# Reordering the end of the light stage, its search's logarithm, and the attention loop's transposes

**Profile.** How to read it: one execution, slowest core, us unless ns; L and a number is a source line. 1 busy time by engine, 2 the same in 40 slices (tenths; PEclk the granted TensorE clock), 3 DMA queues, 4 the chain that set the end, 5 groups by cost and what they waited for, 6 DMA issues and landing times. The chain is left out here.

```text
span 866.0 us, 13219 instructions
## 1 busy us (share of the span) xinstructions
PE 681.3 (79%) x4168; PEld 604.3 (70%) x4168; DVE 645.8 (75%) x1552; ACT 472.6 (55%) x868; POOL 360.8 (42%) x287
## 2 busy tenths in 40 slices
PE   3999888938854999955989999998934794599992
PEld 2788777826744999954768777786733684499992
DVE  5568998588943598874549999999978885457843
ACT  4434333228852555532677898887552794255560
POOL 4832442029611545533154346533333951055442
PEclk9999999968886999996998999999975887699997
DMA  9101000003220112111000000000000312013334
GB/s 344 71 18 55 0 0 0 1 0 122 74 86 25 62 62 85 67 56 36 1 0 2 1 2 0 0 0 1 1 0 1 137 59 92 19 61 116 117 122 145
DMA packets 28608, 44.17 MB, mean 51 GB/s; under 512 B 2304, under 2 KB 23296, under 8 KB 27920
## 3 DMA queue, kind: packets, MB, share of 16 engines
q1 hardware_dynamic: 25344, 35.16, 11.8%
q0 software_dynamic: 3072, 8.39, 2.9%
q10 hardware_dynamic: 144, 0.02, 0.0%
HBM read 26.76 MB, written 16.81 MB: 50 GB/s over the span
## 5 line engine op out<-in xcount | busy, mean ns | idle before, releaser
L1246 ACT ACTIVATE h_gh<-h_hid,g_vec 128x256 fp32r<-128x256 f32 x128 | 61.1, 477 | 93.4 <-PE h_hid L87 93.4
L1290 DVE TENSOR_TENSOR h_gl<-h_hid,h_gh 128x512 fp32r<-128x512 f32 x64 | 44.1, 689 | 52.2 <-ACT h_hid L1247 41.9
L954 DVE SCALAR_TENSOR_TENSOR k_ind<-l_exp,l_u,l_kth 8x512 f32<-8x512 f32 x100 | 73.9, 739 | 4.8 <-ACT l_exp L906 1.3
L87 PE MATMUL h_hid<-h_yg_h,g_w_h 128*128 128x256 f32 x256 | 75.2, 294 | 2.8 <-DVE h_yg_l L1282 2.8
L1784 POOL TENSOR_TENSOR h_si<-h_si,h_xc 128x512 f32<-128x512 f32 x21 | 34.9, 1681 | 100.3 <-ACT h_si L1582 100.3
L87 PE MATMUL h_acc<-g_w_h,h_gh 128*128 128x256 f32 x256 | 72.3, 282 | 2.1 <-DVE h_gl L1290 2.1
L87 PE MATMUL h_hid<-h_yg_h,g_w_l 128*128 128x256 f32 x256 | 73.7, 288 | 0.0
L87 PE MATMUL h_hid<-h_yg_l,g_w_h 128*128 128x256 f32 x256 | 73.6, 287 | 0.0
L87 PE MATMUL h_acc<-g_w_l,h_gh 128*128 128x256 f32 x256 | 72.1, 282 | 0.0
L87 PE MATMUL h_acc<-g_w_h,h_gl 128*128 128x256 f32 x256 | 72.1, 282 | 0.0
L1127 POOL DMA_INDIRECT k_y<-tokens,k_to_gather x32 | 35.1, 1095 | 83.2 <-DVE k_to_gather L1117 43.8
(11 more groups left out here) (327 smaller groups left out, 2358.4 us busy)
## 6 DMA issues: line engine op xcount, KB each, us to landing
tokens<-k_y SPq DMA_DIRECT2D x16, 512.0 KB, 2.8
k_keys<-tokens SPq DMA_DIRECT2D x16, 512.0 KB, 4.1
k_keys<-key_rows SPq DMA_DIRECT2D x14, 256.0 KB, 4.4
out<-g_x SPq DMA_DIRECT2D x7, 512.0 KB, 3.5
g_x<-in_x SPq DMA_DIRECT2D x2, 1536.0 KB, 12.1
raw_ff<-in_w SPq DMA_DIRECT2D x2, 1152.0 KB, 17.1
raw_ff<-in_gw SPq DMA_DIRECT2D x1, 1152.0 KB, 4.9
g_x<-in_x SPq DMA_DIRECT2D x2, 512.0 KB, 5.3
```

The lines of the kernel that those rows point to most:

```text
L87: mm = nc.tensor.matmul(out, st, mv, start=first and n == 0, stop=last and n == len(flat) - 1, skip_group_check=True)
L954: nc.vector.scalar_tensor_tensor(junk, exps, u, w.kth[:, 0:1].broadcast_to([B, N]), ALU.min, ALU.mult, accum_out=w.u[:, (j + 1) % 2:(j + 1 ...
L1246: nc.scalar.activation(w.gh[:, p, u % 2, :], whole, ACT.Gelu, bias=g.b1[:, u:u + 1])
L1290: nc.vector.tensor_tensor(w.gl[:, p, :, :], hid[p][:, :].rearrange("p (u s) -> p u s", u=2), w.gh[:, p, :, :].bitcast(F32), ALU.subtract). ...
```

**Timings so far.**

| | before |
|---|---|
| median of 3 runs | 862.88 us (861.52 to 865.51) |
| the profiled execution's own time | 867.75 us |
| its span in the profile | 866.0 us |
| granted TensorE clock, mean | 0.898 |
| TensorE busy | 681.3 us (79%) |
| VectorE busy | 645.8 us (75%) |
| ScalarE busy | 472.6 us (55%) |
| GpSimd busy | 360.8 us (42%) |

**Reference program.**

```python
def coor_descent_route(x, routing_token, num_tokens):       # num_tokens = 256 of 512
    s = jnp.einsum('bnd,d->bn', x, routing_token)
    constant = EPS * jnp.log(K_ROUTE)
    a, b = 0, -relu(s)
    for _ in range(50):
        a = constant - EPS * logsumexp((s + b) / EPS, axis=-1)
        b = -relu(s + a)
    scores = jnp.exp((s + a + b) / EPS)
    sel_scores, sel_idx = jax.lax.top_k(scores, num_tokens)
    return sel_scores + stop_gradient(1.0 - sel_scores), sel_idx

light_out = ffn(x, light weights)                 # 256 -> 128 -> 256, every token
routed = x[batch_range, sel_idx]
routed_out = ffn(routed, heavy weights) * sel_scores   # 256 -> 1024 -> 256, chosen tokens
return light_out + zeros.at[batch_range, sel_idx].set(routed_out)
# ffn: h = gelu(rms_norm(x) @ w1 + b1); h @ w2 + b2
```

**Patch.** The attention loop transposes the batch two ahead before it projects (TensorE), and splits it before the residual sum (VectorE); the FFN's routing score is written straight into its place. In the light block the shifted row of the search and the sum of the logarithm lie in PSUM. At the end of the first 25 steps ScalarE takes logarithm and exponentials ahead of batch 2's gelu; at the end of the second they are taken behind the high parts of batch 7, and the gelus of batches 6 and 7 come behind the copy of the keys. TensorE's order at the end is changed to match, and batch 1's ranks, chosen rows and gather go into the heavy block.

```diff
@@ -43,7 +43,7 @@
...
 ROW_STEPS = 2 * T + 1
-FFN_STEPS = 3 * T + 2
+FFN_STEPS = 3 * T + 1
 HALF_STEPS = 6
@@ -163,7 +163,7 @@
...
         ln_a = tensors(ctx, nc, "ln_a_", **moments, nb=([P, T], F32))
-        ln_b = tensors(ctx, nc, "ln_b_", st=([P, T, 6], F32), mv=([P, T, 2], F32), s4=([P, T], F32))
+        ln_b = tensors(ctx, nc, "ln_b_", st=([P, T, 6], F32), mv=([P, T, 2], F32))
 
@@ -270,6 +270,8 @@
...
                 pe.wait_ge(ready, T * (n + 1))
+                if src is w.xn and not (isinstance(n, int) and n < 2):
+                    pe.wait_ge(s.a_pilo, KC * (n - 1))
                 for k in range(KC):
@@ -338,9 +340,9 @@
...
                     keys_values(b + 1, range(1, T))
-                project(b)
                 if far:
                     turn(b + 2, w.xn, s.a_xn, s.a_tp)
+                project(b)
 
@@ -509,9 +511,9 @@
...
                     ffn_moments(nc, v, b - 1, g, w.xp, s.a_ffn)
-                residual(b)
                 if far:
                     split_x(b + 2)
+                residual(b)
 
@@ -659,9 +661,7 @@
...
         nc.vector.scalar_tensor_tensor(xp[:, :], xs[t], u.mv[:, t, 0:1], g.token[:, :], ALU.subtract, ALU.mult,
-                                       accum_out=u.s4[:, t:t + 1]).then_inc(step, 1)
-    v.wait_ge(step, base + 3 * T + 1)
-    nc.vector.tensor_copy(g.score[:, cols], u.s4[:, :]).then_inc(step, 1)
+                                       accum_out=g.score[:, bass.ds(b * T + t, 1)]).then_inc(step, 1)
     wait_apart(v, g.loaded, step, base + FFN_STEPS)
@@ -762,7 +762,7 @@
...
                     gf=([P, PAIR, N], F32), gh=([P, PAIR, N], F32R), gl=([P, PAIR, N], F32R), yt_h=([P, KC, N], F32R), yt_l=([P, KC, N], F32R),
-                    row=([B, N], F32), kth=([B, 1], F32), u=([B, 2], F32), u0=([B, 1], F32), parts=([B, PARTS], F32), lu=([B, PARTS], F32), log=([B, 1], F32),
+                    row=([B, N], F32), kth=([B, 1], F32), u=([B, 2], F32), u0=([B, 1], F32), parts=([B, PARTS], F32), lu=([B, PARTS], F32),
                     A=([B, 1], F32), top=([B, 1], F32), minus=([P, P], F32R))
@@ -774,6 +774,7 @@
...
         exps = rank_rows[0:B, :]
+        log = exps[:, 0:1]
         out = banks(ctx, nc, f"l_out{f}", 2)
@@ -847,8 +848,7 @@
...
                     turn(b + 1, (b + 1) % PAIR)
-                up(b, b % PAIR)
-            down(B - 2, 0)
+                    up(b, b % PAIR)
             pe.wait_ge(r.r_step, base + STEPS)
@@ -857,9 +857,10 @@
...
             mm.then_inc(r.r_first, 1)
+            up(B - 1, 1)
+            spread_ranks(nc, pe, f, 0, rank_rows, s, g, kept)
+            down(B - 2, 0)
             down(B - 1, 1)
-            spread_ranks(nc, pe, f, 0, rank_rows, s, g, kept)
-            spread_ranks(nc, pe, f, 1, rank_rows, s, g, kept)
 
@@ -903,7 +904,7 @@
...
                 act.wait_ge(r.r_step, before_window(i) + 1)
-                nc.scalar.activation(exps, d[:, :], ACT.Exp, scale=1.0 / EPS_ROUTE).then_inc(r.r_exp, 1)
+                nc.scalar.activation(exps, exps, ACT.Exp, scale=1.0 / EPS_ROUTE).then_inc(r.r_exp, 1)
 
@@ -921,20 +922,23 @@
...
                 hi_y(b, b % PAIR)
-                if b > 0:
+                if 0 < b < B - 1 and b != WINDOW_END:
                     gelu(b - 1, (b - 1) % PAIR)
...
                     exponents(1)
+                    gelu(b - 1, (b - 1) % PAIR)
+                if b == B - 1:
+                    logarithm(WINDOWS - 1)
+                    act.wait_ge(r.r_step, base + STEPS - 3)
+                    nc.scalar.activation(exps, d[:, :], ACT.Exp, scale=1.0 / EPS_ROUTE).then_inc(r.r_exp, 1)
                 lo_y(b, b % PAIR)
...
                     take(b - 2)
-            logarithm(WINDOWS - 1)
-            act.wait_ge(r.r_step, base + STEPS - 3)
-            nc.scalar.activation(exps, d[:, :], ACT.Exp, scale=1.0 / EPS_ROUTE).then_inc(r.r_exp, 1)
             act.wait_ge(r.r_kt, f + 1)
...
                                  ACT.Copy).then_inc(r.r_kcol, 1)
+            gelu(B - 2, 0)
             gelu(B - 1, 1)
@@ -944,7 +948,7 @@
...
                 n = before_window(i)
-                nc.vector.tensor_scalar(d[:, :], w.row[:, :], w.top[:, 0:1], CAP * EPS_ROUTE, ALU.subtract, ALU.min).then_inc(r.r_step, 1)
+                nc.vector.tensor_scalar(exps, w.row[:, :], w.top[:, 0:1], CAP * EPS_ROUTE, ALU.subtract, ALU.min).then_inc(r.r_step, 1)
                 if i == 0:
@@ -961,9 +965,9 @@
...
                 v.wait_ge(r.r_ln, WINDOWS * f + i + 1)
-                nc.vector.reduce_sum(w.log[:, :], w.lu[:, :], AX.X).then_inc(r.r_step, 1)
+                nc.vector.reduce_sum(log, w.lu[:, :], AX.X).then_inc(r.r_step, 1)
                 v.wait_ge(r.r_step, n + 1)
-                nc.vector.scalar_tensor_tensor(w.A[:, :], w.log[:, :], EPS_ROUTE, w.top[:, :], ALU.mult, ALU.add).then_inc(r.r_step, 1)
+                nc.vector.scalar_tensor_tensor(w.A[:, :], log, EPS_ROUTE, w.top[:, :], ALU.mult, ALU.add).then_inc(r.r_step, 1)
                 v.wait_ge(r.r_step, n + 2)
@@ -1003,11 +1007,6 @@
...
             chosen_rows(nc, v, f, 0, 0, rank_rows, s, kept)
-            v.wait_ge(r.r_next, 16 * (f + 1))
-            for t in range(T):
-                rank(nc, v, f, 1, t, kept.keys[:, 1, :], s, g, kept)
-            coefficients(nc, v, f, 1, s, kept)
-            chosen_rows(nc, v, f, 1, 1, rank_rows, s, kept)
 
@@ -1061,7 +1060,6 @@
...
             gather_rows(nc, pool, f, 0, 0, token_rows, s, kept)
-            gather_rows(nc, pool, f, 1, 1, token_rows, s, kept)
 
@@ -1218,6 +1216,7 @@
...
             turn(0, 0)
+            spread_ranks(nc, pe, f, 1, rank_rows, s, g, kept)
             steps(body)(pe)
@@ -1321,7 +1320,11 @@
...
 
+            v.wait_ge(r.r_next, 16 * (f + 1))
+            ranks(1, range(T))
+            coefficients(nc, v, f, 1, s, kept)
             lo_gathered(0, 0)
+            chosen_rows(nc, v, f, 1, 1, rank_rows, s, kept)
             v.wait_ge(r.r_all, 16 * (B - 2) * (f + 1))
@@ -1360,6 +1363,7 @@
...
 
+            gather_rows(nc, pool, f, 1, 1, token_rows, s, kept)
             steps(body)(pool)
```

**Estimate beforehand.** In each light stage VectorE's search steps were taken as a serial chain. The forecast counted 7 us per stage, 14 in two, and zero in attention with 0.5 us left for small shifts: 848.5 us, range 840 to 856.

**Effect.** The edit saved 2.6% of the run time.

| | before | after |
|---|---|---|
| median | 864.19 us (861.52 to 869.28, 4 runs) | 841.95 us (839.78 to 844.36, 4 runs) |
| ratio, with its 95% interval | | 0.9737 (0.9679 to 0.9794) |
| the profiled execution's own time, span | 867.75, 866.0 us | 843.67, 841.9 us |
| granted clock, mean | 0.898 | 0.916 |

The changed kernel is 22.2 us faster by the medians and 24.1 us by the two spans. This view gives the busy time by engine in six stretches of each execution: attention, light block, heavy block, recurrence with its neighbours, light block, heavy block. The columns are the stretch, its length, busy time and instructions of each engine, granted clock, DMA share and GB/s. First the kernel before.

The account below looks back on a forecast made before the run.

Parts of the forecast that it names:

- The second logarithm 4.6 us sooner in each light block: End of light stage: logarithm's sum from 242.81 to near 238.2, 2.9 us of it from the stage's middle.
- Batch 0's row search near 249: End of light stage: with batch 0's ranks ahead of two down products, its row search starts near 249, not 255.65.
- The end of the block near 256.5, with batch 7's output: Light stage: without batch 1's ranks and gather, its last work ends near 256.5 instead of 267.2.
- First heavy product 9 us sooner, 2 us of it lost to batch 1's later gather: Heavy start: from 272.09 to 263 despite 1.3 us more waiting; less 2 us for the gather, 7 us per stage.
- Zero in attention, one wait traded for another: Attention loop: TensorE's 1.79 us wait for VectorE's split becomes about 1.8 us for the last normalized tile; zero gain.
- The rival: Attention: 2 us lost in each of six batches, heavy start 3 us more per stage; about 867 us; no separate chance given.

**Why the prediction was right, and which of its steps missed.**

The prediction was 848.5 us, between 840 and 856, from the 862.9 us known then, a gain of 14 us. The kernel took 841.95 us against 864.19 measured beside it, a gain of 22.2. The main cause is the one forecast: at the end of each light block VectorE's chain of search, logarithm, keys, ranks and gather was held up by ScalarE and TensorE doing work of the last batches first. With only that order put back the kernel took 853.06 us, 11.1 of the 22.2 us. Batch 1's ranks and gather put back cost 4.4 us, the attention part with its helper 4.7, and the edits at the end of the first 25 steps nothing that the times show; that is 20.2 us together.

- **The second logarithm 4.6 us sooner in each light block.** It came 4.6 us sooner (242.8 - 189.5 = 53.3 us behind the start of the block before, 236.5 - 187.8 = 48.7 after, by the sum on VectorE, 0.24 us behind ScalarE's logarithm). Right in size, but its parts were mis-sized. 2.9 us were to come from the end of the first 25 steps and 1.7 us from the end of the second. The first part did give the search 2.7 us (its exponentials came at 26.0 instead of 28.7 us behind the start). But the second logarithm needs the search's last step and a free ScalarE. In the changed kernel the search was done at 46.4 and ScalarE was ready at 48.5, so 2.0 us were waited out. With all edits at the end of the first 25 steps undone, batch 2's gelu first and the small tiles in SBUF, the search came last, the logarithm was 0.9 us later, and the kernel took 841.98 us, the same by the times. With the gelu alone put first again, ScalarE was ready 1.4 us sooner (47.1), the logarithm came 0.7 us sooner, and the kernel took 839.85 us: that move bought nothing. The second part gave 3.6 us instead of 1.7: with the order at the end put back, the logarithm came at 52.1 us behind the start, against 48.5.
- **Batch 0's row search near 249.** It started at 247.3; 1.7 us of the difference are attention's. Right.
- **The end of the block near 256.5, with batch 7's output.** It ended at 252.8 with batch 0's gather, and the output was done at 252.3. 1.7 us of the difference are attention's; by the other 2.0 us this term was mis-sized. I priced the last down products at the lower of TensorE's two rates (1.2 GHz), as before, where the granted clock was 0.50 and batch 7's took 3.8 us. They now follow the up product and the rank transpose without a gap, and batch 7's took 2.2 us at a granted clock of 1.00 (2.4 GHz). Two of them at the lower rate would have put the output 3.3 us later, by estimate. In the timeline of TensorE before, one of their matmuls took 0.41 us, and in the one after 0.28:

```profile
252.26 0.41 PE L87 MATMUL l_tp<-g_w_h,l_gl 128*128 128x256 f32 x1
```

```profile
248.07 0.28 PE L87 MATMUL l_tp<-g_w_h,l_gl 128*128 128x256 f32 x1
```

- **First heavy product 9 us sooner, 2 us of it lost to batch 1's later gather.** It came 11.2 us sooner in the first FFN (82.6 to 71.3 us behind the start), because the block ended sooner: the 6.3 us from the block's end to this product were priced right (4.9 as before, 1.3 more for batch 1's ranks). The wait for the gather was 2.1 us. With batch 1's ranks and gather back in the light block the block ended 5.4 us later but the wait was gone, and the kernel took 846.36 us, so the move was worth 4.4 us in all. Net, the two FFNs gained 8.8 and 9.8 us where 7 each were forecast.
- **Zero in attention, one wait traded for another.** The trade was right: TensorE waited 1.66 us for the last normalized tile, as 1.79 us for the split before. The step that missed is that the loop's length depends on more than this wait. From VectorE's first row of `a_pit_l` to the light block it took 148.0 us before and 143.8 after; 142.9 to 143.8 in six traces with the new order, 145.7 with the old order put back. Two stretches of it, before and after, in the view of busy time by stretch (the column behind the five engines is the granted clock):

```profile
120.00:140.00 20.00, 18.20 (x108) 16.24 (x106) 16.71 (x56) 7.46 (x15) 4.96 (x3) 0.91 0.00 0
140.00:160.00 20.00, 18.20 (x107) 16.27 (x106) 13.54 (x39) 7.30 (x14) 4.96 (x3) 0.91 0.00 0
```

```profile
120.00:140.00 20.00, 18.34 (x117) 15.95 (x116) 15.46 (x60) 8.38 (x17) 5.19 (x3) 1.00 0.00 0
140.00:160.00 20.00, 18.34 (x119) 16.15 (x118) 12.31 (x43) 8.94 (x17) 5.22 (x3) 1.00 0.01 1
```

  In these stretches a batch took 20.4 to 20.5 us at a granted clock of 0.91 and 18.6 to 18.7 at 1.00. With the old attention part put back, these two stretches ran at 1.00 and such a batch took 18.7 to 18.8 us; its one stretch at 0.83 held a batch of 22.4 us. The batches that ran at 1.00 in both kernels took 18.7 to 19.9 us before and 18.9 to 20.2 after. So at the same clock the order gains nothing, as forecast, and the difference goes with the clock. Of the whole loop's gain only some 1.7 us reached the light block in the profiled pair, since the first batch had been 2.6 us later after the change (44.1 against 41.5 us). In four of the other traces with the new order it was not late (41.1 to 41.8), so this delay is not the price of the order.
- **The recurrence was not counted at all.** The helper that lost its copy of the score serves the recurrence too, and that stretch became 3.8 us shorter. With the attention part and this helper as before, the kernel took 846.61 us and the recurrence 273.1 us; with the copy alone put back 842.88 us and 270.9 us; five traces without the copy had 268.5 to 268.8 us. The copy accounts for about 2 us by one trace. The rest, some 2 us, goes with a granted clock of 0.83 instead of 0.91 to 1.00 between 60 and 80 us behind the recurrence's start; its cause is not settled.

Taken together, the two FFNs were to give 14 us and gave 18.6 in the profiled pair; attention and the recurrence were to give none and gave 5.5. All misses lie on one side, so the time fell near the lower end of the range, and it is the range's width, not the sum, that held it there.

The rival, a time of 867 us by a doubled attention wait and a later heavy start, did not come: in attention the old wait went when the new one came, and the first heavy product was priced right from the block's end on.

**What to carry to other kernels.**

Where one engine runs a long serial chain and others serve it between pieces of their own work, look at the end of the chain first: what stands ahead of the request in the server's program order is paid in full there, while time won in the middle can be waited out at the next request. Note for each request when the chain and when the server is ready: an order that helps the one can make the other late by as much, as batch 2's gelu did. Moving work across a block's end is worth what the next block does not have to wait for, here some 2 us of the 5.4 by which the block's end moved. And look up every caller of a helper that a change edits.

**What the runs showed of the hardware.**

**A short VectorE operation that waits out GpSimd.** This timeline of the kernel before shows GpSimd and VectorE at the end of the first window, the small tiles in SBUF:

```profile
214.84 1.90 POOL L1025 TENSOR_TENSOR k_y<-k_y,g_nb 128x1024 f32<-128x1024 f32 x1
...
215.36 1.38 DVE L966 SCALAR_TENSOR_TENSOR l_A<-l_log,l_top 8x1 f32<-8x1 f32 x1
```

After, with one input in PSUM, beside a GpSimd operation of the same kind and size:

```profile
211.56 1.89 POOL L1020 TENSOR_TENSOR k_y<-g_x,g_rr 128x1024 f32<-128x1024 f32 x1
...
212.70 0.15 DVE L970 SCALAR_TENSOR_TENSOR l_A<-l_exp,l_top 8x1 f32<-8x1 f32 x1
213.06 0.74 DVE L951 TENSOR_SCALAR l_exp<-l_row,l_top 8x512 f32<-8x512 f32 x1
```

One column took 1.38 us and ended when GpSimd's operation did (216.74 for both); with one input in PSUM it took 0.15. With the tiles back in SBUF it took 1.41 again. The Trainium skill, page "SBUF — State Buffer", section "SBUF: two separate sides", describes the pair of ports that the two engines share as "an exclusive lock, not a bandwidth split"; these rows agree.

**The same code at two clocks.** In the run with only the copy of the score put back, these are the nine microseconds behind the first window's end in the first and in the second FFN:

```profile
211.30:220.30 9.00, 5.86 (x19) 5.10 (x20) 8.58 (x25) 7.26 (x13) 6.74 (x5) 0.62 0.26 91
...
676.00:685.00 9.00, 5.84 (x36) 4.96 (x37) 8.58 (x25) 8.62 (x17) 7.14 (x6) 1.00 0.25 90
```

The second logarithm came 49.5 us behind the start in the first, 47.2 in the second. Four traces have this order of the light block, the changed kernel's among them, with eight light blocks in all. In five of them the granted clock of this stretch was 0.81 and the logarithm came at 48.2 to 48.5; in two it was 0.62, with 49.4 and 49.5; in one it was 1.00, with 47.2. In a stage that ScalarE and TensorE bound together, 2 us thus go with the clock. The Trainium skill, page "TensorE: Matmul & The Clock Gate", section "What's actually happening", calls the number of matmuls that run at the lower clock after a kernel's start run-variable. This trace shows the like in the middle of a kernel, within one execution (0.62 and 1.00 for the same instructions). In the attention loop the clock was below 1.00 in both traces with the old order, in different batches (0.91, and once 0.83), and at 1.00 from 41 to 160 us in all six traces with the new order. That the order is the cause is likely by this count, and not shown.

**The table load.** Each took 1.28 us, and where the next activation waited for nothing else it began 0.01 to 0.02 us behind it. The Trainium skill, page "ScalarE: Activation LUTs", section "What ACT_TABLE_LOAD costs", has 1283 ns for the load, which these rows match, and 1380 ns more for a drain, which they don't show: at 210.86 the load began 0.02 us behind the activation before it. The measurement decides; a change of function cost 1.3 us here.
